# Batch 0's normalisation by ScalarE's square root and a Newton step, zero matmuls in TensorE's pauses, and another VectorE order in the head of an attention kernel

### Which function is being tuned?

```python
def _gn(v, G=16, eps=1e-5):            # groups lie along the last spatial axis
    B_, H_, W_, C_ = v.shape
    g = v.reshape(B_, H_, W_, G, C_ // G)
    m = jnp.mean(g, axis=(1, 2, 4), keepdims=True)
    s = jnp.var(g, axis=(1, 2, 4), keepdims=True)
    return ((g - m) / jnp.sqrt(s + eps)).reshape(v.shape)

xf = x.reshape(b, c, n)                # x here is _gn(x)
q = jnp.einsum('oc,bcn->bon', Wq, xf) + bq[None, :, None]
k = jnp.einsum('oc,bcn->bon', Wk, xf) + bk[None, :, None]
v = jnp.einsum('oc,bcn->bon', Wv, xf) + bv[None, :, None]
content_content = jnp.einsum('bci,bcj->bij', q, k)
rel = (rel_h + rel_w).reshape(c, n)
content_position = jnp.einsum('cp,bcj->bpj', rel, q)
attention = jax.nn.softmax(content_content + content_position, axis=-1)
out = jnp.einsum('bcj,bij->bci', v, attention)
# result: x + out
```

### What does the change do?

For batch 0 alone, ScalarE takes the square root of the variance plus epsilon, and VectorE inverts it and does one Newton step (four small operations); the Exp table is loaded after the root instead of at the start. TensorE multiplies a tile of zeros into a scores bank at four places of the head (10, 3, 5 and 3 matmuls of 512 columns). The two u chunks come ahead of v's weight transposes. VectorE does batch 1's local statistics and the cast of share after the z and u work of batch 0, not in the middle of it. Inside batch 0 three operations move to another step: batch 1's first z rest from step 4 to 3, batch 2's sum from step 3 to 2, the split of the sums from steps 4 and 5 to 3 and 4.

```diff
@@ TensorE
+            def keep_busy(n):
+                for _ in range(n):
+                    pe.matmul(scores[1][:, 0:Q], zeros[:, 0:P], zeros[:], start=True, stop=True)
...
-            pe.wait_ge(const_ready, 6)
+            pe.wait_ge(const_ready, 7)
+            keep_busy(10)
             group_stat(0, ("mean", 0), "ahead")
+            keep_busy(3)
             group_stat(0, ("var", 0), "ahead")
+            keep_busy(5)
             prepare_a()
             prepare_bias()
-            prepare_v()
-
             pe.wait_ge(prep_read, 1)
             u_chunk(0, 0, 0, 0, "ahead", 0)
             u_chunk(0, 0, 0, 1, "ahead", 0)
+            prepare_v()
+            keep_busy(3)
             batch(0, 0, "first")
@@ ScalarE
-                act.preload_act_table(ACT.Exp)
+                act.preload_act_table(ACT.Sqrt)
...
+            def take_root():
+                act.wait_ge(stage_read, stage_use(0, ("var", 0), "ahead") + 1)
+                act.activation(root[:], var_eps[:], ACT.Sqrt).then_inc(root_done, 1)
+                act.preload_act_table(ACT.Exp)
...
-                    if s == 4:
+                    if s == 3:
                         part_high(0, 2)
...
             prepare()
+            take_root()
             prepare_high(0)
             for k in range(KC):
                 z_high_half(k, 0)
+            z_high_half(0, 1)
+            z_high_half(1, 1)
+            u_high(0, 0, stage_use(0, ("u", 0), "ahead"), None)
+            u_high(0, 1, stage_use(0, ("u", 1), "ahead"), None)
             prepare_high(1)
-            u_high(0, 0, stage_use(0, ("u", 0), "ahead"), None)
-            z_high_half(0, 1)
-            u_high(0, 1, stage_use(0, ("u", 1), "ahead"), None)
-            z_high_half(1, 1)
@@ VectorE
+            def invert_root():
+                dve.wait_ge(root_done, 1)
+                dve.reciprocal(guess[:], root[:]).then_inc(newton, 1)
+                dve.wait_ge(newton, 1)
+                dve.tensor_tensor(correction[:], var_eps[:], guess[:], ALU.mult).then_inc(newton, 1)
+                dve.wait_ge(newton, 2)
+                dve.scalar_tensor_tensor(out=correction[:], in0=correction[:], scalar=-0.5, in1=guess[:],
+                                         op0=ALU.mult, op1=ALU.mult).then_inc(newton, 1)
+                dve.wait_ge(newton, 3)
+                dve.scalar_tensor_tensor(out=rstd[:], in0=correction[:], scalar=1.5, in1=guess[:],
+                                         op0=ALU.add, op1=ALU.mult).then_inc(rstd_done, 1)
...
-                    if s == 5:
+                    if s == 4:
                         part_low(0)
...
-                    if s == 4:
+                    if s == 2:
+                        sum_x(2, 0)
+                    if s == 3:
                         z_low(1, 1, 0)
-                    if s == 3:
-                        sum_x(2, 0)
...
             centre(0, 0, 0, 1, "ahead")
-            local_stats(1, 0)
-
-            dve.wait_ge(const_ready, 6)
-            dve.tensor_copy(share_r[:], share[:]).then_inc(share_done, 1)
-            for k in range(KC):
-                scale_half(k, 0)
+            invert_root()
+            scale_half(0, 0)
+            scale_half(1, 0)
             prepare_low(0, at_lo, at_hi, scores[0][:, 0:HALF])
-            for k in range(KC):
-                z_low_half(k, 0, k + 1)
+            z_low_half(0, 0, 1)
+            z_low_half(1, 0, 2)
             prepare_bias()
             prepare_r(0, 0)
+            scale_half(0, 1)
+            scale_half(1, 1)
             u_add(0, 0, "ahead", 0)
-            for k in range(KC):
-                scale_half(k, 1)
+            z_low_half(0, 1, 3)
             prepare_r(1, 0)
+            z_low_half(1, 1, 4)
+            u_add(0, 1, "ahead", 0)
             u_low(0)
-            u_add(0, 1, "ahead", 0)
-            z_low_half(0, 1, 3)
             u_low(1)
-            z_low_half(1, 1, 4)
+            local_stats(1, 0)
+            dve.wait_ge(const_ready, 7)
+            dve.tensor_copy(share_r[:], share[:]).then_inc(share_done, 1)
             local_stats(1, 1)
             first_batch()
@@ GpSimd
+                pool.memset(zeros[:].bitcast(F32), 0.0).then_inc(const_ready, 1)
...
-            scale_z(0, 0, 0, "ahead", [])
             batch(0, 0, "first")
```

More of the change, by code:

```diff
@@ L134, in attention_block @@
         share_mean = sb("share_mean", [P, P])
+        zeros = sb("zeros", [P, Q], F32R)
+        root = sb("root", [P, GROUPS])
+        guess = sb("guess", [P, GROUPS])
+        correction = sb("correction", [P, GROUPS])
         both = sb("both", [P, 2 * GROUPS])
@@ L171, in attention_block @@
         rstd_done = sem("rstd_done")
+        root_done = sem("root_done")
+        newton = sem("newton")
         part_hi = sem("part_hi")
@@ L968, in prepare @@
                 pool.memset(epsilon[:], EPS).then_inc(const_ready, 1)
-                pool.wait_ge(const_ready, 5)
+                pool.memset(zeros[:].bitcast(F32), 0.0).then_inc(const_ready, 1)
+                pool.wait_ge(const_ready, 6)
                 pool.affine_select(out=ident[:], in_=ident[:], compare_op=ALU.not_equal, fill=1.0, base=0,
@@ L977, in centre, with scale_z @@
                 pool.tensor_tensor(f, f, over_positions(mean), ALU.subtract).then_inc(centred[k], 1)
-            def scale_z(b, ahead, z, part_of, blocks=range(KC)):
+            def scale_z(b, ahead, z, part_of):
                 pool.wait_ge(stage_read, stage_use(b, ("var", ahead) if at_once(b + ahead) else ("both", 2), part_of) + 1)
@@ L985, in scale_z @@
                 pool.wait_ge(rstd_done, b + ahead + 1)
-                for k in blocks:
+                for k in range(KC):
                     pool.wait_ge(centred[k], b + ahead + 1)
```

### What does the profiler show before the change?

One profiled execution on the slowest core, in us unless ns is written; L12 is line 12 of the kernel. 1 busy time (PEld: TensorE's weight loads), 2 busy tenths in 40 slices (PEclk: granted clock), 3 DMA queues, 4 the chain that ended last, 5 costly groups with the idle time before them and its releaser, 6 DMA issues.

```text
span 1795.3 us, 25246 instructions
## 1 busy us (share of the span) xinstructions
PE 1777.5 (99%) x8579; PEld 1501.5 (84%) x8579; DVE 1448.0 (81%) x1655; ACT 1125.1 (63%) x1440; POOL 559.8 (31%) x323
## 2 busy tenths in 40 slices
PE   7899999999999999999999999999999999999999
PEld 6788888888888888888888888888888888888888
DVE  6888888888878888888888788888888887888766
ACT  3666666666666666666666666666666666666654
POOL 3233332233331333322333313333223333233310
PEclk9999999999999999999999999999999999999999
DMA  2555445554454554455554555545555546555545
GB/s 93 138 136 147 118 128 140 147 134 130 113 154 129 131 147 119 129 137 145 139 129 113 155 129 129 146 119 131 135 143 142 129 110 154 133 129 123 124 106 129
DMA packets 121078, 236.07 MB, mean 131 GB/s; under 512 B 14048, under 2 KB 14816, under 8 KB 121056
## 3 DMA queue, kind: packets, MB, share of 16 engines
q1 hardware_dynamic: 119968, 235.19, 51.5%
q10 hardware_dynamic: 1088, 0.59, 0.1%
HBM read 67.96 MB, written 33.55 MB: 57 GB/s over the span
## 4 chain that ended last, share of the span: by engine, by line
PE 97%; DVE 2%; ACT 0%; issue 0%; DMA 0%; DVEq 0%
PE scores L424 39%; PE sums L446 13%; PE sums L447 13%; PE sums L448 13%; PE stage L407 3%; PE stage L406 3%; PE stage L405 3%; PE stage L392 3%; PE stage L390 3%; PE stage L391 3%; DVE neg_max L815 0%; DVE blocks L810 0%; PE scores L484 0%; PE scores L486 0%; PE scores L485 0%
## 5 line engine op out<-in xcount | busy, mean ns | idle before, releaser
L815 DVE TENSOR_REDUCE neg_max<-scores 128x1 f32<-128x1024 f32 x256 | 312.8, 1222 | 185.0 <-PE scores L424 184.8
L590 ACT ACTIVATE probs<-scores,neg_max 128x1024 f32<-128x1024 f32 x256 | 285.5, 1115 | 211.1 <-DVE neg_max L815 210.4
L810 DVE STREAM_TRANSPOSE blocks<-probs 128x1024 f32<-128x1024 f32 x256 | 317.6, 1241 | 98.1 <-ACT probs L596 91.2
L446 PE MATMUL sums<-pt_hi,v_hi 128*128 128x512 f32 x1008 | 392.4, 389 | 0.1
L447 PE MATMUL sums<-pt_lo,v_hi 128*128 128x512 f32 x1008 | 392.2, 389 | 0.0
L448 PE MATMUL sums<-pt_hi,v_lo 128*128 128x512 f32 x1008 | 392.1, 389 | 0.0
L1000 POOL TENSOR_TENSOR u_lo<-u_sum,u_hi 128x512 fp32r<-128x512 f32 x126 | 163.1, 1295 | 727.5 <-ACT u_hi L557 727.5
L800 DVE TENSOR_TENSOR pt_lo<-pt_raw,pt_hi 128x1024 fp32r<-128x1024 f32 x252 | 340.3, 1350 | 16.5 <-ACT pt_hi L583 16.2
L596 ACT ACTIVATE probs<-probs,row_inv 128x1024 f32<-128x1024 f32 x256 | 295.2, 1153 | 86.5 <-DVE row_inv L820 86.5
L424 PE MATMUL scores<-z_hi,u_hi 128*128 128x512 f32 x1024 | 321.5, 395 | 2.3 <-DVE z_lo L759 2.3
L424 PE MATMUL scores<-z_lo,u_hi 128*128 128x512 f32 x1024 | 317.5, 391 | 0.0
(11 more groups left out here) (84 smaller groups left out, 2244.2 us busy)
## 6 DMA issues: line engine op xcount, KB each, us to landing
pt_raw<-blocks SPq DMA_DIRECT2D x512, 256.0 KB, 4.7
resid<-in_x SPq DMA_DIRECT2D x64, 512.0 KB, 5.1
out<-resid SPq DMA_DIRECT2D x63, 512.0 KB, 5.2
front<-in_x SPq DMA_DIRECT2D x30, 1024.0 KB, 4.8
front<-in_x SPq DMA_DIRECT2D x4, 512.0 KB, 4.8
out<-resid SPq DMA_DIRECT2D x4, 128.0 KB, 2.0
wq_sb<-in_L_conv_Wq ACTq DMA_DIRECT2D x1, 256.0 KB, 3.3
wk_sb<-in_L_conv_Wk ACTq DMA_DIRECT2D x1, 256.0 KB, 4.0
```

Of the source, the lines that this page charges most:

```text
L446: pe.matmul(sums[:, c, :], v_hi[:, t, w], pt_hi[:, slot, j, :], start=(t == 0), stop=False)
L590: act.activation(probs[:, s % 2, :].rearrange("p (q t r) -> p q t r", q=QUADS, r=Q32), scores[s % 2][:].rearrange("p (t r q) -> p q t r", ...
L810: dve.transpose(blocks[:, slot, :, :, at], probs[:, s % 2, :].rearrange("p (q t r) -> p q t r", q=QUADS, r=Q32)).then_inc(turned, 1)
L815: dve.tensor_reduce(neg_max[:, s % 2:s % 2 + 1], scores[s % 2][:], AX.X, ALU.max, negate=True).then_inc(max_done, 1)
```

### What were the times without the change?

| | before |
|---|---|
| median of 3 runs | 1796.17 us (1793.32 to 1796.35) |
| the profiled execution | 1797.09 us, span 1795.3 us |
| TensorE matmul busy (PE) | 1777.5 us, 99% |
| VectorE busy (DVE) | 1448.0 us, 81% |
| ScalarE busy (ACT) | 1125.1 us, 63% |
| GpSimd busy (POOL) | 559.8 us, 31% |
| chain that ended last | PE 97%, DVE 2% |

### What did the forecast say?

The prediction took TensorE, busy in 9 tenths or more of every slice after the head, as the bound. Gains of 3.5 us through the first tile and 4.4 in batch 0 sum to 7.9: 1788.3 us, range 1784.5 to 1793.5.

### Faster or slower?

Run time stayed within half a per cent, down by 0.28%.

The time fell from 1796.17 us to 1790.25 us (medians of 9 runs each; 1793.27 to 1797.03 before, 1788.53 to 1792.84 after); the ratio on record is 0.9972, 95% interval 0.9963 to 0.9981 (5.0 us; the two medians are 5.9 us apart). The profiled execution took 1790.25 us with a span of 1788.4 us, against a span of 1795.3 us before: 6.9 us less.

A forecast was written before the change was run, and what follows sets the result against it.

The forecast's parts named there:

- After the head there is no slack, so the gain stays to the end: Behind the head: TensorE is busy in 9 tenths or more of every later slice, so time gained earlier stays.
- The root comes 2.1 us sooner, so u comes 2.4 us earlier: Head, batch 0: ScalarE's root and four VectorE operations give the inverse root about 12.8 us, u about 15.8.
- VectorE reaches the first score tile's inputs 3 us earlier, since batch 1's local statistics (2 x 1.64 us) no longer lie in the middle: Head, VectorE: last inputs about 3 us earlier, partly given back because the statistics now precede the first row maximum.
- The clock at the first score tile is unchanged: First score tile: granted clock stays at 0.55, since about 2.5 us of idle TensorE still stand ahead.
- Through the first tile 3.5 us: Start through the first score tile: total gain of 3 to 4 us, taken as 3.5.
- The 2.68 us pause goes, and 1.7 us of half-clock matmuls with it: 4.4 us: Batch 0: moving the sum and batch 1's z rest a step earlier ends TensorE's pause and slow matmuls behind it.
- The forecast's way to the other side: Head: zeros leave TensorE at low clock, A's product 3 us later, new batch 0 pause; 1800 us; slower 0.04.

### Why was the prediction right, and where its terms were off?

The forecast was 1788.3 us (1784.5 to 1793.5), faster. The measured median is 1790.25 us, ratio 0.9972 with the interval 0.9963 to 0.9981: the direction and the range held. By the medians 5.9 us of the 7.9 forecast came, by the ratio 5.0.

**The main cause** of the gain is that TensorE gets through the first 60 us sooner, ahead of a stream that never waits for long again, in two places.

First, u, the product of the normalised batch z with the matrix A, starts 3.46 us earlier (14.77 us against 18.23). In the kernel before, TensorE had no pause between 8.93 us and u: what held u was TensorE's own work ahead of it, at the slow rate.

```profile
10.66 3.76 PE L326 MATMUL scores<-wk_sb,wq_sb 128*128 128x256 f32 x8
...
14.21 1.71 PE L335 MATMUL sums<-bq_sb,wk_sb 128*128 128x1 f32 x8
...
15.78 1.95 PE L340 MATMUL sums<-rel_sb,wq_sb 128*128 128x64 f32 x8
...
16.79 1.28 DVE L759 TENSOR_TENSOR z_lo<-front,z_hi 128x512 fp32r<-128x512 f32 x2
...
17.52 1.06 PE L350 MATMUL sums<-ident,wv_sb 128*128 128x128 f32 x4
```

The PE lines are A's product, the two bias products and the transposes of v's weights; the DVE line is VectorE making z's rest. The same place in the kernel after, up to u:

```profile
12.96 1.05 PE L342 MATMUL sums<-bq_sb,wk_sb 128*128 128x1 f32 x8 [0.53 <-DMA rel_sb<-in_L_conv_rel_w]
...
13.71 1.28 DVE L794 TENSOR_TENSOR z_lo<-front,z_hi 128x512 fp32r<-128x512 f32 x2
...
13.87 1.08 PE L347 MATMUL sums<-rel_sb,wq_sb 128*128 128x64 f32 x8
...
14.77 0.48 PE L402 MATMUL stage<-z_hi,at_hi 128*128 128x512 f32 x1
```

Of the 3.46 us, 0.12 are an earlier start of A's product (10.54), 1.13 lie between its start and the bias products (2.42 us instead of 3.55, although a wait of 0.53 us for a DMA is new there), 1.50 in the bias products (1.81 instead of 3.31), both because zero matmuls had brought TensorE to its full rate, and 0.71 are v's transposes, which now stand behind u. The shorter root is what lets z keep up. In three executions u did wait for z, and started 0.83 us after VectorE began z's rest `z_lo`. By this an estimate of where z alone would have let u start is 17.6 us before (`z_lo` from 16.79) and 14.5 after (from 13.71): in both kernels within 0.7 us of TensorE's own work, so both had to become shorter. From the start of var_eps to the inverse root it took 2.1 us with ScalarE's root and four VectorE operations (9.59 to 11.7) where GpSimd's power took 4.1 (10.86 to 14.95). Without the zeros u starts at 17.49 us, with the zeros but GpSimd's power at 16.46.

Second, moving batch 2's sum and batch 1's z rest one step earlier cuts the pause ahead of batch 1's first u chunk from 2.68 to 0.90 us. With only these moves the old kernel fell from 1795.16 to 1792.87 us (ratio 0.9987, 0.9978 to 0.9996); with all but them the time was 1794.21 against 1795.83 us (0.999, 0.9981 to 0.9999).

The ledger of the two profiled executions, in us, each line from the start of the point in the line above it to the start of its own:

| stretch | before | after | difference |
|---|---|---|---|
| start to the first u matmul | 18.23 | 14.77 | -3.46 |
| to the first score tile | 7.30 | 6.31 | -0.99 |
| to the second score tile | 7.31 | 6.68 | -0.63 |
| to batch 1's first u chunk | 22.48 | 20.72 | -1.76 |
| to batch 1's statistics | 26.01 | 24.42 | -1.59 |
| to the end | 1713.97 | 1715.50 | +1.53 |
| sum | 1795.30 | 1788.40 | -6.90 |

Against the forecast's terms this is 5.08 us up to the second score tile (3.5 forecast), 3.35 from there to batch 1's statistics (4.4 forecast) and 1.53 given back, which the sum did not have. One term was too small and the other too large; that the sum came as near is partly luck.

**"After the head there is no slack, so the gain stays to the end": right.** In eight profiled executions (the old kernel, the changed one twice, and five variants) the time behind batch 1's statistics was 1713.9 or 1715.5 us, whatever the head did. This is why a few microseconds in a head of 20 us could be forecast for a kernel of 1796 us at all.

**"The root comes 2.1 us sooner, so u comes 2.4 us earlier": right in direction, but this was not the path, and the size was too small.** It was 3.46 us. The forecast took GpSimd's power for what u waited for. In the old kernel u stood behind TensorE's own slow matmuls, and with the root 2.0 us sooner but no zeros (12.96 us instead of 14.95) u gained only the 0.74 us of the moved transposes. The sum had put A's product next on the path and had left TensorE's rate for it and for the bias products open; that was the larger part. The statistics ran at the full rate as well, 0.62 us instead of 1.00 for the first four, so var_eps was read 1.27 us sooner and the root was there 3.3 us sooner, not 2.1.

**"VectorE reaches the first score tile's inputs 3 us earlier, since batch 1's local statistics (2 x 1.64 us) no longer lie in the middle": the reason does not hold.** In the old kernel only one of the two lay there, and VectorE still had to wait 1.12 us for GpSimd's power behind it, so it cost nothing; the other, at 26.78 us, already stood behind the z and u work.

```profile
12.08 1.64 DVE L710 BATCH_NORM_STATS2 local<-front 128x6 f32<-128x128 f32 x8
...
14.98 1.29 DVE L754 TENSOR_TENSOR front<-front,rstd 128x512 f32<-128x512 f32 x2 [1.12 <-POOL rstd L984]
```

With the root there at 11.7 us it would have been in the way, so the move goes with the shorter root and has no gain of its own to book. The new order was not run alone, so how much of the 0.99 us between u and the first score tile it gives and how much the faster u matmuls give is open.

**"The clock at the first score tile is unchanged": wrong for the profiled execution, right for others.** It was 1.00 there after the change, but in the second execution of the same kernel the stretch from 24.0 to 29.1 us had 0.67. It matters less than it did: from the first to the second score tile the new kernel takes 6.68 us at the full clock and 7.28 with the low one, because VectorE's statistics of batch 1 end that stretch; in the old order it was 5.76 and 7.31.

**"Through the first tile 3.5 us": too small, 5.1 us** in the profiled pair (32.84 to 27.76). In the second execution of the changed kernel it was 0.9 us, since TensorE stayed slow through the statistics and A's product.

**"The 2.68 us pause goes, and 1.7 us of half-clock matmuls with it: 4.4 us": the pause was over-sized, and the second term is not a fixed one.** 0.90 us of the pause stayed, now ended by a rest of v (`v_lo`, from 47.74 us). The stretch behind it did run at the full clock after the change, 1.59 us shorter. But with the old steps put back the same 2.68 us pause came back, and in the one execution traced the full clock stayed. So the low clock there is something an execution may or may not have. How often it came is open: that trace is of one of the fastest executions (1790.86 us, median 1794.21), and by the ratios (0.999 against 0.9972) the old steps cost about 3.2 us in the median, more than the 1.8 us of the pause, with intervals that touch at 0.9981. Some low clock may well go with the pause in most executions.

**What the sum left out: 1.5 us are given back at batch 1's statistics.** The 1.8 us pause there stands in both kernels. In the profiled execution of before no low clock followed; in that of after the clock was 0.52 from 74.6 to 77.6 us, and the score tile behind the pause took 4.55 us instead of 2.95. Of the seven profiled executions with this pause three had the low clock and four had none; with the pause filled by zero matmuls the clock stayed at 1.00, but that kernel took 1791.10 us, and its profiled execution had low stretches in its head instead.

**The forecast's way to the other side, that the zeros leave TensorE at the low rate and push A's product back by 3 us, came true in one execution, but not at the price named.** In the second execution of the changed kernel A's product started at 13.50 us, 2.84 later than before, and u at 18.22. No other pause opened, and it took 1792.85 us, not 1800.

Such low stretches and slow starts, which differ from execution to execution, fit the groups in which the times of one kernel lie: the changed kernel took 1788.5 to 1788.7 us in three runs, 1790.2 to 1791.2 in five and 1792.84 in one; run again it took 1789.1 to 1789.5 in four and 1792.9 in two. The fastest three had a mean granted clock of 1.000, the five behind them 0.998 or 0.999. Only one execution of the middle group and one of the slowest were traced. The page of the Trainium skill "TensorE: Matmul & The Clock Gate", section "What's actually happening", says that the warm-up is run-variable: the same kernel has a different number of slow matmuls from run to run. The traces here agree: behind the ten zero matmuls of the same kernel the four statistics matmuls took 0.62 us in one execution and 1.03 in another. What decides in which executions the clock falls or stays was not isolated. How much the zeros bring in the median is open as well: without them the ratio was 0.998 (0.9971 to 0.999), with them 0.9972 and 0.9969, and the intervals overlap.

### What carries over to other kernels?

In a kernel whose main loop keeps TensorE busy, look for gain in the first and last stretches. List TensorE's pauses there with what ends each, and also its matmuls at the slow rate, which show as busy time and not as a pause, and check with a late marker that the rest has constant length; what is saved ahead of it then arrives in full. Before you take one engine's result for what another engine waits for, look whether that other engine was idle at all. Where two paths end almost together, shorten both: of the 3.46 us at u, 0.74 came without the zeros and 1.77 without the shorter root. Zero matmuls in a pause can bring the full rate forward, but in some executions they don't, so book them as a chance, take the low-clock term of a sum as a range, and judge by many runs, not by one pair of traces.

### What did the runs show of the hardware that was not expected?

- Behind a pause of 1.8 us, with dense matmuls ahead of it, the granted clock fell to its lower level (1.2 GHz; 0.52 on average between 74.6 and 77.6 us) in three profiled executions and not in four others; behind a pause of 2.68 us in one execution and of 3.02 us in another it stayed at 1.00.
- The clock can fall with hardly a pause ahead: in the kernel that also had zeros in batch 1's pause it was 0.64 from 9.5 to 14.3 us, where TensorE was busy for the whole stretch with five zeros and A's product; just ahead it ran small statistics matmuls, and its last pause, before 7.46 us, was 0.59 us.
- At the start of the head the granted-clock column reads 1.00 although the matmuls run at the slow rate: in the second execution of the changed kernel it was 1.00 while five zero matmuls took 2.48 us, 1.41 us at the full rate. There the durations tell the rate, not the column.
